# First expert layer: the subtraction that ends the rounding of the gated products runs on VectorE instead of GpSimd

### What does this kernel compute?

```python
def mxfp8_qdq(x):                      # BLOCK = 32, E4M3_MAX_POW2 = 8, E4M3_MAX = 448
    xb = x.reshape(shp[:-1] + (shp[-1] // BLOCK, BLOCK))
    amax = jnp.max(jnp.abs(xb), axis=-1, keepdims=True)
    exp = jnp.floor(jnp.log2(jnp.where(amax > 0, amax, 1.0)))
    scale = jnp.exp2(jnp.clip(exp - E4M3_MAX_POW2, -127.0, 127.0))
    q = jnp.clip(xb / scale, -E4M3_MAX, E4M3_MAX).astype(jnp.float8_e4m3fn)
    return (q.astype(x.dtype) * scale).reshape(shp)
...
h1, h3 = (h13[:, :hidden], h13[:, hidden:])
h = jax.nn.silu(h1) * h3               # the gated products
hq = mxfp8_qdq(h)                      # rounded
routed_out = jax.lax.ragged_dot(hq, jnp.swapaxes(w2q, 1, 2), counts)
```

### What was edited?

The subtraction of `hm` moves from GpSimd to VectorE, directly behind the addition, as one more link of the same chain of dependent instructions. The semaphore that told GpSimd of the addition goes; the one that the clip waits for is now raised by VectorE.

```diff
-        hm_ready, hr_ready, hq_ready, dh, dc = (
-            sem("hm_ready"), sem("hr_ready"), sem("hq_ready"), sem("dve_h"), sem("dve_clip"))
+        hr_ready, hq_ready, dh, dc = (
+            sem("hr_ready"), sem("hq_ready"), sem("dve_h"), sem("dve_clip"))
...
-                ch_ = Chain(dve, dh, 5)
+                ch_ = Chain(dve, dh, 6)
...
                     if has(0):
                         ch_.link(mx_magic(nc, ch_.link, blocks(hv[u]), hleast[u][:, :], blocks(hm[u])))
-                        nc.vector.tensor_tensor(hv[u][:], hv[u][:], hm[u][:], ALU.add).then_inc(hm_ready, 1)
+                        ch_.link(nc.vector.tensor_tensor(hv[u][:], hv[u][:], hm[u][:], ALU.add))
+                        nc.vector.tensor_tensor(hv[u][:], hv[u][:], hm[u][:], ALU.subtract).then_inc(hr_ready, 1)
                         ch_.end()
...
-                def period(j, u, has):
-                    k = 2 * j + u
-                    if has(0):
-                        pool.wait_ge(hm_ready, k + 1)
-                        nc.gpsimd.tensor_tensor(hv[u][:], hv[u][:], hm[u][:], ALU.subtract).then_inc(hr_ready, 1)
-
-                groups(period, pool, 0, 0)
```

### Where does the old version spend its time?

One profiled execution on the slowest core, in us unless ns is written; L12 is line 12 of the kernel. 1 busy time (PEld: TensorE's weight loads), 2 busy tenths in 40 slices (PEclk: granted clock), 3 DMA queues, 4 the chain that ended last, 5 costly groups with the idle time before them and its releaser, 6 DMA issues. The chain is left out here.

```text
span 2042.2 us, 29827 instructions
## 1 busy us (share of the span) xinstructions
PE 1653.7 (81%) x8294; PEld 1092.3 (53%) x8294; DVE 1185.5 (58%) x2772; ACT 882.0 (43%) x2794; POOL 675.0 (33%) x662
## 2 busy tenths in 40 slices
PE   4878789644556488879999999999998787999965
PEld 3555544432333366646666666666665654777743
DVE  2888658678887455546666566665665321333255
ACT  3665610141441378735555455555455222333311
POOL 0333256124227210143434344434342075000174
PEclk9988889576877699979999999999999788999988
DMA  3111710010222000200000000000010522333332
GB/s 104 42 39 39 304 52 0 1 50 28 68 78 75 29 13 10 114 13 7 7 5 5 5 8 8 5 5 5 8 47 0 170 94 96 104 104 104 93 105 81
DMA packets 68154, 108.53 MB, mean 53 GB/s; under 512 B 9723, under 2 KB 55323, under 8 KB 67355
## 3 DMA queue, kind: packets, MB, share of 16 engines
q1 hardware_dynamic: 58371, 83.23, 12.2%
q0 software_dynamic: 8704, 23.08, 3.6%
q10 hardware_dynamic: 1008, 1.31, 0.2%
HBM read 59.99 MB, written 41.31 MB: 50 GB/s over the span
## 5 line engine op out<-in xcount | busy, mean ns | idle before, releaser
L1594 ACT ACTIVATE x_prob<-x_s,x_nb,x_rs 128x256 f32<-128x256 f32 x256 | 142.5, 562 | 183.5 <-DVE x_nb L1703 183.2
L510 ACT ACTIVATE a_prob<-a_ps_s,a_nmax 128x128 f32<-128x128 f32 x512 | 180.9, 399 | 17.9 <-DVE a_nmax L601 17.9
L2203 POOL DMA_INDIRECT m_got<-moe_out,m_slot_u x64 | 61.5, 961 | 237.6 <-DMA moe_out<-m_ysb 210.9
L1504 PE MATMUL x_s<-x_kT,x_qT 128*128 128x256 f32 x512 | 134.4, 386 | 0.0
L1761 POOL TENSOR_TENSOR xT<-x_own,x_other 128x512 f32<-128x512 f32 x64 | 81.0, 1265 | 161.2 <-DVE x_other L1646 136.1
L1522 PE MATMUL x_o<-x_pT,x_v 128*128 128x512 f32 x256 | 123.4, 605 | 6.3 <-ACT x_pT L1602 6.3
L1453 PE MATMUL x_F<-w_x_wq,x_xT 128*128 128x512 f32 x256 | 121.9, 599 | 7.1 <-ACT x_kT L1585 7.1
L1928 PE MATMUL m_bank<-mxq,xT 128*128 128x352 f32 x256 | 97.4, 512 | 31.6 <-DVE m_hs L2121 31.1
L510 ACT ACTIVATION_READ_ACCUMULATOR a_prob<-a_ps_s,a_nmax 128x1 f32 x512 | 122.3, 239 | 0.0
L1530 PE MATMUL x_p<-w_x_wo,xT 128*128 128x256 f32 x512 | 113.2, 379 | 0.0
L2135 DVE TENSOR_TENSOR m_h<-m_bank,m_sl 128x176 f32<-128x176 f32 x79 | 27.0, 342 | 142.5 <-ACT m_sl L2081 142.5
(11 more groups left out here) (320 smaller groups left out, 4018.2 us busy)
## 6 DMA issues: line engine op xcount, KB each, us to landing
moe_in<-zero SPq DMA_DIRECT2D x20, 512.0 KB, 13.9
m_xs<-moe_in SPq DMA_DIRECT2D x79, 128.0 KB, 2.0
moe_out<-m_ysb SPq DMA_DIRECT2D x79, 128.0 KB, 1.7
a_wv<-in_L_ffn_mxw SPq DMA_DIRECT2D x12, 512.0 KB, 3.7
w_ex_gu<-in_L_ffn_expert_gu SPq DMA_DIRECT2D x1, 5632.0 KB
mx_out<-mx_ysb SPq DMA_DIRECT2D x10, 512.0 KB, 3.2
a_xs<-X SPq DMA_DIRECT2D x32, 128.0 KB, 2.9
w_ex_down<-in_L_ffn_expert_down SPq DMA_DIRECT2D x1, 2816.0 KB
```

What stands on the lines that cost most here:

```text
L510: m = nc.scalar.activation(prob[:, h, :], ps_s[:, bank, at, :], ACT.Exp, bias=nmax[:, bank, at:at + 1], accum_out=sums[u][:, h:h + 1])
L1504: m = nc.tensor.matmul(ps_s[i % 2][:, e, :], qT[u][:, h // REP, h % REP, :], kT[u][:, h // REP].rearrange("p t s -> p (t s)"), start=True, ...
L1594: m = nc.scalar.activation(prob[i % 2][:, e, :], ps_s[i % 2][:, e, :], ACT.Exp, bias=nb[:, h:h + 1], scale=rs[u][:, h:h + 1], accum_out=su ...
```

### How fast was the old version?

| | before |
|---|---|
| median of 3 runs | 2048.04 us |
| lowest, highest | 2047.46, 2048.21 us |
| profiled execution, its own time | 2044.33 us |
| its span | 2042.2 us |
| mean granted TensorE clock | 0.904 |
| PE busy | 1653.7 us (81%) |
| DVE busy | 1185.5 us (58%) |
| ACT busy | 882.0 us (43%) |
| POOL busy | 675.0 us (33%) |

### What did the forecast say?

The prediction took VectorE to bound the ten groups of the first expert layer: 11.3 us added in nine groups less 1.2 us back in the last is +10.1 us, giving 2058.2 us, with a range of 2053.5 to 2062.5 us.

### Faster or slower?

The kernel needs nearly the same time, 0.36% more.

| | before | after |
|---|---|---|
| median of 11 runs each | 2048.04 us | 2054.73 us |
| lowest, highest | 2040.87, 2049.64 us | 2049.85, 2059.37 us |
| ratio of after to before | | 1.0036, 95% interval 1.0023 to 1.0049 |
| profiled execution, its own time | 2044.33 us | 2050.37 us |
| its span | 2042.2 us | 2048.6 us |

What follows compares the result with a forecast made beforehand.

Steps and rivals of the forecast that it cites:

- VectorE sets the pace in this stretch: Ten groups of the first expert layer: VectorE busy 58.17 of 60 us, TensorE 36.13, so added VectorE work lengthens the layer.
- GpSimd's subtraction of 2.36 us was hidden in nine groups of ten: In nine groups it ran beside VectorE's products and limits of the next group and cost VectorE nothing.
- One more dependent instruction on VectorE costs 1.26 us, 11.3 us in nine groups: Groups 0 to 8: the moved subtraction adds 1.26 us to each period, 11.3 us in all.
- The last group, where nothing covered GpSimd, gives 1.2 us back: Last group: the clip starts about 2.52 us after the addition instead of 3.68 us, so 1.2 us come back.
- All of it reaches the end: Behind the last clip, transposes, down product, store, gathers and next stages are all later by +10.1 us, no slack absorbing it.
- The strongest rival: Later TensorE-bound stages: shifted clock drops shorten them by some 8 us, ending at about 2050 us; chance 0.05 for within 0.2%.

### Why was the prediction right?

The main cause of the slowdown: in the ten groups of the first expert layer VectorE is the bounding engine, busy for 58.17 of 60 us, and the change gave it one more dependent 1.22 us instruction in every group. The period of a group went from 8.76 to 10.02 us, and the stretch from the first gated product to the start of the last clip (the clip is the step that waits for the subtraction) from 89.0 to 99.0 us. The kernel took 2054.73 us against 2048.04 us, ratio 1.0036 (1.0023 to 1.0049).

The prediction had five steps.

- *VectorE sets the pace in this stretch.* Right. After the change it was as full as before, 58.18 of 60 us, while TensorE, ScalarE and GpSimd all did less in that time. With four more dependent 1.22 us instructions in every group the stretch grew to 149.8 us, 12.7 us for each of them over the ten groups.
- *GpSimd's subtraction of 2.36 us was hidden in nine groups of ten.* Right. With the subtraction left out on both engines the period stayed at 8.76 us and only 2.2 us of the stretch went (89.0 to 86.8). With a GpSimd operation of 1.89 us put back beside the changed kernel's products, each of these took 414 ns against 415 without it.
- *One more dependent instruction on VectorE costs 1.26 us, 11.3 us in nine groups.* Right: 10.02 - 8.76 = 1.26 us. The figure came from the same operation with the same shape on the same engine elsewhere in the kernel, which is why it fitted so closely.
- *The last group, where nothing covered GpSimd, gives 1.2 us back.* Right. The clip starts 2.52 us after the addition instead of 3.68 us. With the subtraction moved to VectorE in the last group alone, the first gather of the results started 1.2 us sooner behind that addition than in the kernel before. The sum, +10.1 us, compares with +10.0 and +10.3 us of the stretch in two profiles of the changed kernel.
- *All of it reaches the end.* Shown as far as the gathers: the first one starts 11.1 us after the start of the last clip before, after the change, and with one more instruction in every group, and 11.0 us with four more. To the end it is borne out by the larger addition: with four more instructions in every group the whole rose by 60.8 us by the medians, where this step gives 60.5. For the change alone the two timings gave 6.7 and 8.4 us by the medians, with intervals that end at 10.0 and 11.9 us. This is where the forecast of 2058.2 us lay 3.5 us too high, and the measured time came out near the lower end of its range, 2053.5 us. A lasting difference of some 2 us outside the stretch can't be ruled out: the two timings fall short by 3.3 and 1.9 us, and without the subtraction too the kernel came out 2.0 us lower than its stretch says, but with one more instruction it lay 4.0 us higher and with four more level. Its cause, if it is one, stays open.

What the forecast did not have in its sum is the scatter of the stages that the change does not touch. In the first profile after, the expert layer's first product came 3.3 us early, at 513.7 us; in a second profile of the same kernel it came at 520.5 us, 6.8 us later, and 2.4 us of this arose in the first 230 us of the program. The mean granted TensorE clock up to 230 us was 0.93 in the first profile and 0.91 in the second, and from 230 to 265 us 0.88 and 0.81; in both stretches the profile with the lower clock lost time. The mean clock alone does not give the time, though: in the kernel before it was 0.78 from 230 to 265 us, lower than both, and that profile kept within 0.3 us of the pace of the second one. That the step from the clock to the time is causal is argued from the first pair, not tested. The Trainium skill, "TensorE: Matmul & The Clock Gate", Part 1, says that the place where the clock rises differs from run to run for one kernel; these two profiles agree, with a clock of 0.83 and 0.79 from 240 to 260 us.

The strongest rival, that a shift of the later stages moves the drops of the granted clock and gives 8 us back, did not come about. From the last clip to the end it took 1436.2 us before and 1435.9 us after, and 1436.5 us with the shift of 60.8 us; over all kernels run, 1432.0 to 1440.0 us without any order by the size of the shift.

### What carries over to other kernels?

Before work is moved to a faster engine, look at which engine is full in that stretch, not at how long the operation takes: 2.36 us on an engine with time to spare were cheaper than 1.22 us on the one that sets the pace. In a pipelined loop the same move can still pay in the last iteration, where nothing covers the slower engine; here it was worth 1.2 us up to the first gather when made there alone. And when a change is worth a few microseconds in a long program, measure its own stretch in the trace between two fixed instructions, since the untouched stages scattered by nearly 10 us from one execution to another.

### What did the runs show of the hardware that was not expected?

A GpSimd operation with inputs in SBUF (128x1024 f32) ran at 1.89 us beside VectorE's products (one input in PSUM) and reduction (one input), and slowed neither (414 ns against 415, 1219 ns against 1220). Beside the clip, whose instructions read two tensors from SBUF, it was not free: started 0.05 us after the clip's first instruction it took 2.93 us, and the clip's second instruction, which came next, 2.79 us instead of 1.22. The ends fit taking turns: 617.40 us (end of the first clip instruction) plus 1.89 is 619.29 us, near GpSimd's end at 619.15 us, and 619.15 plus 1.22 is 620.37 us, near the second one's end at 620.23 us. The Trainium skill, "SBUF — State Buffer", section "SBUF: two separate sides", calls the ports that the two engines share an exclusive lock that whichever starts first holds for its whole instruction; the trace agrees to within 0.15 us.
